# Two buffers each for the x and h rows of a node tile in the first layer of a graph network

### What is the reference?

```python
h = jnp.maximum(_layernorm(x, axis=-1), 0.0)
act_self = h @ W_self
support = h @ W_neighbor
gathered = support[edge_src] * edge_weight[:, None]
act_neighbor = jax.ops.segment_sum(gathered, edge_dst, num_segments=N_NODES)
x = x + act_self + act_neighbor + bias
```

### What was edited?

The x and the h rows of a tile get two buffers each, with a semaphore for each pair. The load of a tile waits for the tile two back, not one back, to have been added up (`tile_x1`). The second h buffer and the transposed tile `hT` move to a free part of the tensor mlp. VectorE waits for the load itself before it adds the bias. Behind the loop, the load of the first of the last four tiles is issued ahead of the last radial rows.

```diff
--- before.py
+++ after.py
@@ -450,7 +450,9 @@
         A = flat23[:, 0:HB * WG].rearrange("p (h w) -> p h w", w=WG)
         rows_1 = flat23[:, 6664:10760].rearrange("p (s k d) -> p s k d", s=2, k=8)
         r3_1 = flat23[:, 10760:11784].rearrange("p (s n) -> p s n", s=2)
-        xt_in, ht_in, hT = (flat23[:, 11784 + k * D:11784 + (k + 1) * D] for k in range(3))
+        xt_in = [flat23[:, 11784 + k * D:11784 + (k + 1) * D] for k in range(2)]
+        ht_in = [flat23[:, 11784 + 2 * D:11784 + 3 * D], mlp[:, 2048:2048 + D]]
+        hT = mlp[:, 2048 + D:2048 + 2 * D]
         r1 = mlp[:, 0:512]
         r2 = mlp[:, 512:1536].rearrange("p (s n) -> p s n", s=2)
         attr = mlp[:, 1536:1792].rearrange("p (s n) -> p s n", s=2)
@@ -498,8 +500,9 @@
         z1_ready, r1_ready, z2_ready, r2_ready, z3_ready, r3_ready = (
             edge_sem(n) for n in ("z1_ready", "r1_ready", "z2_ready", "r2_ready", "z3_ready", "r3_ready"))
         r3_stored = [edge_sem(f"r3_stored{b}") for b in range(2)]
-        tile_in, tile_tp, tile_ht, tile_self, tile_xb, tile_x1, x1_stored = (
-            edge_sem(n) for n in ("tile_in", "tile_tp", "tile_ht", "tile_self", "tile_xb", "tile_x1", "x1_stored"))
+        tile_in = [edge_sem(f"tile_in{b}") for b in range(2)]
+        tile_tp, tile_ht, tile_self, tile_xb, tile_x1, x1_stored = (
+            edge_sem(n) for n in ("tile_tp", "tile_ht", "tile_self", "tile_xb", "tile_x1", "x1_stored"))
         group_in, group_step, group_f, group_tp, group_cols = (
             edge_sem(n) for n in ("group_in", "group_step", "group_f", "group_tp", "group_cols"))
         column_step = edge_sem("column_step")
@@ -543,11 +546,11 @@
                     sp.wait_ge(z1_ready, turn - 1)
                     sp.dma_start(attr[:, b, :], row_of(attr16, w)).then_inc(attr_in[b], 16)
 
-                def load_tile(t, turn, n=P):
-
-                    sp.wait_ge(tile_x1, turn)
-                    sp.dma_start(xt_in[0:n, :], x[ds(t * P, n), :]).then_inc(tile_in, 16)
-                    sp.dma_start(ht_in[0:n, :], h_tab[ds(t * P, n), :]).then_inc(tile_in, 16)
+                def load_tile(t, b, turn, n=P):
+
+                    sp.wait_ge(tile_x1, turn - 1)
+                    sp.dma_start(xt_in[b][0:n, :], x[ds(t * P, n), :]).then_inc(tile_in[b], 16)
+                    sp.dma_start(ht_in[b][0:n, :], h_tab[ds(t * P, n), :]).then_inc(tile_in[b], 16)
 
                 def load_group(g, turn):
 
@@ -574,14 +577,14 @@
                                 load_attr(k * VU + (m + 3), (m + 3) % 2, pz * NU + k * VU + (m + 3))
                             if i + 1 in TILED:
                                 n = TILED.index(i + 1) + 1
-                                load_tile(k * len(TILED) + n, pz * NTR + k * len(TILED) + n)
+                                load_tile(k * len(TILED) + n, n % 2, pz * NTR + k * len(TILED) + n)
                             if i == S_FROM:
                                 load_group(k + 1, pz * NG + k + 1)
                     for e in range(LEFT):
+                        t = NTR - LEFT + e
+                        load_tile(t, t % 2, pz * NTR + t, P if t < NTR - 1 else NLAST)
                         if e == 0:
                             load_attr(NU - 1, (NU - 1) % 2, pz * NU + (NU - 1))
-                        t = NTR - LEFT + e
-                        load_tile(t, pz * NTR + t, P if t < NTR - 1 else NLAST)
                     sp.sem_inc(settled1, 1)
 
             @block.gpsimd
@@ -675,8 +678,8 @@
                         act.dma_start(edge_i[r * GC:(r + 1) * GC, :], src[0:GE].rearrange("(c e) -> c e", e=P)).then_inc(group_in, 16)
                     act.dma_start(edge_w[2 * GC:3 * GC, :], weight[0:GE].rearrange("(c e) -> c e", e=P)).then_inc(group_in, 16)
                     act.dma_start(edge_d[GC:2 * GC, :], dst[0:GE].rearrange("(c e) -> c e", e=P)).then_inc(group_in, 16)
-                    act.dma_start(xt_in, x[0:P, :]).then_inc(tile_in, 16)
-                    act.dma_start(ht_in, h_tab[0:P, :]).then_inc(tile_in, 16)
+                    act.dma_start(xt_in[0], x[0:P, :]).then_inc(tile_in[0], 16)
+                    act.dma_start(ht_in[0], h_tab[0:P, :]).then_inc(tile_in[0], 16)
                     act.wait_ge(z1_ready, pz * NU + 1)
                     act.dma_start(attr[:, 0, :], row_of(attr16, 2)).then_inc(attr_in[0], 16)
                     nc.scalar.activation(r1, ps[:, ZA, :], ACT.Silu).then_inc(r1_ready, 1)
@@ -806,12 +809,12 @@
                     if i == U - 1:
                         pe.sem_inc(dense_done, 1)
 
-                def tile_a(turn, n=P):
-
-                    pe.wait_ge(tile_in, turn * 32 + 32)
+                def tile_a(s, half, turn, n=P):
+
+                    pe.wait_ge(tile_in[s], (pz * ((NTR + 1 - s) // 2) + half) * 32 + 32)
                     pe.wait_ge(tile_x1, turn)
                     for b in range(2):
-                        mm = nc.tensor.transpose(tile_ps[:, b * P:b * P + n], ht_in[0:n, b * P:(b + 1) * P], ident[0:n, 0:n])
+                        mm = nc.tensor.transpose(tile_ps[:, b * P:b * P + n], ht_in[s][0:n, b * P:(b + 1) * P], ident[0:n, 0:n])
                     mm.then_inc(tile_tp, 1)
 
                 def tile_b(turn, n=P):
@@ -835,7 +838,7 @@
                     first(1, pz * (NU // 2), pz * NU)
                     second(pz * NU)
                     pe.wait_ge(group_cols, pz * NG + 1)
-                    tile_a(pz * NTR)
+                    tile_a(0, 0, pz * NTR)
                     pe.wait_ge(r1_ready, pz * NU + 2)
                     tile_b(pz * NTR)
                     with pe.Fori(0, NPER) as k:
@@ -859,7 +862,8 @@
                                 if j == 0 and i in TILED:
                                     if TILED.index(i) == 0:
                                         pe.wait_ge(group_cols, pz * NG + k + 1)
-                                    tile_a(tile)
+                                    n = TILED.index(i) + 1
+                                    tile_a(n % 2, k * (len(TILED) // 2) + n // 2, tile)
                                 if j == 0 and HIS[i]:
                                     dense(k, i)
                                 if j == 0 and i == S_FROM + 2:
@@ -887,7 +891,7 @@
                         if e == 0:
                             pe.wait_ge(group_cols, pz * NG + NG)
                         n = P if e < LEFT - 1 else NLAST
-                        tile_a(tile, n)
+                        tile_a((NTR - LEFT + e) % 2, (NTR - LEFT + e) // 2, tile, n)
                         sums(use, k9, e, 1)
                         tile_b(tile, n)
                     pe.sem_inc(settled1, 1)
@@ -987,20 +991,25 @@
                     nc.vector.tensor_tensor(cols[:, 4, :], cols[:, 4, :], cols[:, 3, :], ALU.subtract).then_inc(group_cols, 1)
                     dve.wait_ge(group_cols, turn + 1)
 
-                def tile_ht_copy(turn, n=P):
+                def tile_ht_copy(turn, b, uses, n=P):
 
                     dve.wait_ge(tile_tp, turn + 1)
                     dve.wait_ge(tile_self, turn)
                     nc.vector.tensor_copy(hT.rearrange("p (b n) -> p b n", b=2)[:, :, 0:n],
                                           tile_ps.rearrange("p (b n) -> p b n", b=2)[:, :, 0:n]).then_inc(tile_ht, 1)
-                    nc.vector.tensor_tensor(xt_in[0:n, :], xt_in[0:n, :], bias_sb[0:n, :], ALU.add).then_inc(tile_xb, 1)
-
-                def tile_out(turn, n=P):
+                    dve.wait_ge(tile_in[b], uses * 32 + 32)
+                    nc.vector.tensor_tensor(xt_in[b][0:n, :], xt_in[b][0:n, :], bias_sb[0:n, :], ALU.add).then_inc(tile_xb, 1)
+
+                def tile_out(turn, b, n=P):
 
                     dve.wait_ge(tile_self, turn + 1)
                     dve.wait_ge(x1_stored, turn * 16)
                     dve.wait_ge(tile_xb, turn + 1)
-                    nc.vector.tensor_tensor(x1o[0:n, :], xt_in[0:n, :], tile_ps[0:n, :], ALU.add).then_inc(tile_x1, 1)
+                    nc.vector.tensor_tensor(x1o[0:n, :], xt_in[b][0:n, :], tile_ps[0:n, :], ALU.add).then_inc(tile_x1, 1)
+
+                def x_use(half, b):
+
+                    return pz * ((NTR + 1 - b) // 2) + half
 
                 def bases(n):
 
@@ -1021,9 +1030,9 @@
                     hot(start, pz * R1, 0, 0, 1)
                     group_rows(pz * NG)
                     group_columns(pz * NG)
-                    tile_ht_copy(pz * NTR)
+                    tile_ht_copy(pz * NTR, 0, x_use(0, 0))
                     chunk_one(0, 0, fresh=True)
-                    tile_out(pz * NTR)
+                    tile_out(pz * NTR, 0)
                     with dve.Fori(0, NPER) as k:
                         for i in range(U):
                             u = start + (k * U + i)
@@ -1044,13 +1053,14 @@
                                         hot(u + 1, use_next, k, i + 1, j)
                                 if j == 0:
                                     if i in TILED:
```

(10 more changed lines are left out.)

### What does the profiler show before the change?

The page is one execution under the profiler, slowest core; times in us unless marked ns, Lnnn a source line. Parts: engine busy times, 40 slices in busy tenths (PEclk is TensorE's granted clock), DMA queues, the critical chain, the costliest instruction groups (busy, mean ns, idle before and its releaser), DMA issues. The chain is left out here.

```text
span 4056.7 us, 87619 instructions
## 1 busy us (share of the span) xinstructions
PE 3675.2 (91%) x23420; PEld 2848.1 (70%) x23420; DVE 2899.7 (71%) x7504; ACT 2102.0 (52%) x6864; POOL 2809.9 (69%) x2936
## 2 busy tenths in 40 slices
PE   4999999999999999889999999999999999999974
PEld 3878877877877887776666666666666666666654
DVE  7675575576566567367888888888888888888866
ACT  5454354354345345265555555555555555555532
POOL 6777777777777777617777777777777777777702
PEclk9999999999999999999999999999999999999987
DMA  7555555555455555474555555555555455555423
GB/s 224 156 166 151 147 166 150 146 165 155 143 164 157 148 153 162 129 267 130 133 133 132 133 133 134 133 132 133 133 133 132 132 133 132 134 134 132 129 80 115
DMA packets 491309, 587.92 MB, mean 145 GB/s; under 512 B 247997, under 2 KB 345905, under 8 KB 490306
## 3 DMA queue, kind: packets, MB, share of 16 engines
q0 software_dynamic: 139312, 378.46, 34.5%
q1 hardware_dynamic: 314714, 146.43, 12.8%
q10 hardware_dynamic: 37020, 59.89, 4.1%
HBM read 492.38 MB, written 92.12 MB: 144 GB/s over the span
## 5 line engine op out<-in xcount | busy, mean ns | idle before, releaser
L1136 POOL DMA_INDIRECT work<-up_tab,work x1616 | 1540.0, 953 | 496.3 <-issue 454.6
L1419 ACT ACTIVATE work<-work 128x64 f32<-128x64 f32 x4848 | 1201.3, 334 | 835.7 <-DMA work<-up_tab,work 835.7
L598 POOL DMA_INDIRECT acc<-h_tab,rec_sb x1264 | 1196.8, 947 | 476.4 <-issue 414.0
L1447 PE MATMUL ps<-mlp,work 128*128 128x128 f32 x3232 | 763.5, 318 | 147.0 <-DVE work L1492 137.5
L1447 PEld LDWEIGHTS ps<-mlp,work 128*128 128x128 f32 x3232 | 494.4, 192 | 472.4 <-issue 297.4
L1434 PE MATMUL ps<-m_diag,work 128*128 128x512 f32 x1616 | 809.8, 625 | 9.4 <-DMA work<-r_tab 9.4
L783 PEld LDWEIGHTS ps<-work,acc 128*128 128x128 f32 x5056 | 634.2, 192 | 152.2 <-issue 128.0
L783 PE MATMUL ps<-work,acc 128*128 128x128 f32 x5056 | 650.6, 276 | 13.6 <-DVE work L909 13.6
L1450 PE MATMUL ps<-mlp,work 128*128 128x32 f32 x3232 | 630.3, 277 | 0.0
L1449 PE MATMUL ps<-mlp,work 128*128 128x32 f32 x3232 | 498.2, 236 | 0.0
L1450 PEld LDWEIGHTS ps<-mlp,work 128*128 128x128 f32 x3232 | 494.0, 193 | 0.0
(11 more groups left out here) (235 smaller groups left out, 4272.5 us busy)
## 6 DMA issues: line engine op xcount, KB each, us to landing
r_tab<-acc ACTq DMA_DIRECT2D x202, 256.0 KB
work<-r_tab SPq DMA_DIRECT2D x202, 256.0 KB
work<-up_tab,work POOLq DMA_INDIRECT x1616
acc<-h_tab,rec_sb POOLq DMA_INDIRECT x1264
mlp<-in_edge_attr SPq DMA_DIRECT2D x199, 64.0 KB
h_tab<-work SPq DMA_DIRECT2D x10, 640.0 KB, 7.6
work<-x_tab SPq DMA_DIRECT2D x1, 6400.0 KB, 21.2
x_tab<-mlp ACTq DMA_DIRECT2D x48, 128.0 KB
```

The costliest lines, as they stand in the source:

```text
L598: pool.indirect_dma_start(out=rows_1[:, s, q, :], out_offset=None, in_=h_tab, in_offset=bass.IndirectOffsetOnAxis(ap=rec_i[:, i, q:q + 1], ...
L1136: pool.indirect_dma_start(out=rows_g[:, s, q, :], out_offset=None, in_=table, in_offset=bass.IndirectOffsetOnAxis(ap=idx[:, s, q:q + 1], a ...
L1419: last = nc.scalar.activation(x1s[:, j, v, g, :], rows_g[:, s, q, (v + 1) * C:(v + 2) * C], ACT.Copy, scale=sh[:, s, a:a + 1])
L1447: nc.tensor.matmul(bank[:, 0:4 * W], pair[:, 2, :], hot[:, 1:5, :].rearrange("p a w -> p (a w)"), start=(g == 0), stop=False)
```

### What were the times without the change?

| | |
|---|---|
| median of 3 runs | 4062.06 us (4059.81 to 4067.56) |
| the profiled execution | 4058.82 us, its span 4056.7 us |
| mean granted clock of TensorE over the span | 0.979 |
| busy share of the span: TensorE, its weight loads, VectorE, ScalarE, GpSimd | 91%, 70%, 71%, 52%, 69% |
| TensorE busy from 250 to 1600 us | 1295.40 of 1350 us |
| TensorE busy from 1700 to 1720 us | 10.94 of 20 us |

### What was predicted before the run?

TensorE sets the loop's pace; behind it the last tile's load chain holds up the next stage. About 7.3 us of wait, 1.7 and 0.6 us of clock sum to about 9.5 us, giving 4053.0 us, between 4048 and 4059.

### Did it help?

About level: a run takes 0.21% less time than it did.

| | before | changed |
|---|---|---|
| median of 20 runs each | 4067.61 us (4059.81 to 4071.55) | 4058.01 us (4050.84 to 4061.11) |
| the profiled execution, its span | 4058.82 us, 4056.7 us | 4050.84 us, 4048.8 us |
| TensorE busy, 250 to 1600 us | 1295.40 us | 1295.97 us |

The ratio of the changed kernel to the one before is 0.9979, with a 95% interval of 0.9972 to 0.9985: faster by 0.21%, which of 4067.61 us is 8.5 us (6.1 to 11.4). The medians are 9.6 us apart.

What follows compares the result with a forecast made beforehand.

Steps and rivals of the forecast that it cites:

- The main cause: Four tiles behind the loop: asking for the last tile sooner removes about 7.3 us of TensorE's wait; the loop gives nothing.
- Nothing else on the path changes: End of the first layer's loop to the next stage: apart from the last tile's transfer beside the gathers, the path stays unchanged.
- the sum of about 9.5 us: Tail behind the loop: about 7.3 us less wait, 1.7 us on the 16 products, about 0.6 on the self product.
- slow down by up to 2 us beside the last gathers: Last tile's load behind the loop: now running beside the last gathers, its transfer may take 2 us longer.
- The clock's terms: Products behind the last tile's wait: a shorter gap keeps the clock up, saving 1.7 us there, about 0.6 on the self product.
- The rival that the shape of the transfer was the cause: Last tile's 106-row load: in two pieces it lands in 3 to 5 us, wait under 3 us, about 4060 us; no chance given.

### What the forecast had right, and which of its steps failed

**The main cause was named rightly.** The forecast was that the loop gives nothing and that the gain is the last tile's wait. In the kernel before, TensorE stood 7.97 us for that tile's 106 rows, which were asked for only when the tile ahead had been added up. With the change they are asked for 7.35 us sooner, counted from the end of the loop's last dense product, and their transposes wait for nothing. With the two-back loads left to the last four tiles alone the kernel took 4056.0 us where the one before took 4064.2 (ratio 0.9982, 0.9973 to 0.9991); with them in the loop alone it took 4061.1 (0.9992, 0.9983 to 1.0002), and the wait was there again at 7.70 us. In the traces of before and after the loop itself differs by 0.08 us in 1606.

**"Nothing else on the path changes" failed.** The forecast took 7.3 us off the wait: the last tile lands some 1.4 us after the sums ahead of it, and nothing else is waited for. What it left out is that the last gathers of the last unit land only some 4 us ahead of the point where the tile had landed. GpSimd begins a gather each 1.25 us (0.95 us of work and 0.30 us between), so eight gathers take 10 us, while a unit of the tail takes TensorE 6 to 8 us. The last gather was issued by 1705.01 us in the kernel before and by 1706.55 with the change, both times 28.0 us after the end of the loop's last dense product: asking for the tile sooner does not move it. Before, the 8 us wait for the tile hid its landing. With the change the second half of the last sums began at 1710.94 us, released by that landing. Counted from the end of the loop this is 32.38 us in place of 36.83, so 4.45 us were saved where the forecast had some 7.3. The 2.9 us between them are what is missing from the sum of about 9.5 us: the tail grew shorter by 6.57 us.

**What the last tile's transfer did beside the gathers.** The forecast let the tile's landing slow down by up to 2 us beside the last gathers. Its last packets moved between 1707 and 1708 us, some 10 us after the request, as before; what came later were the gathers. The first four of the last unit landed 4.7 us after the fourth was issued, and TensorE stood 2.02 us for them. Before the change the sums did not wait 3.5 us after that issue, and with the change and the tile in pieces of 96 and 10 rows not even 2.8 us after it. So the waiting came with the tile's long transfer and went with it. It cost the end nothing: the sums that it held up and the transposes were done at about 1709.8 us, and the last gathers landed 1.16 us later.

**The clock's terms had the right size, but not for the reason given.** The forecast gave 1.7 us for the 16 sums behind the gap and 0.6 us for the product behind them, since a shorter gap should leave the clock up. They took 3.66 and 1.60 us before and 2.05 and 1.03 us after: 1.6 and 0.6 us saved. But the clock did not stay up. The granted clock fell to 0.50, the 1.2 GHz level, after the change too, behind the wait for the first gathers: 0.74 from 1706 to 1708 us and 0.50 from 1708 to 1710. The 16 sums there took 3.17 us, not 1.95, in time that the last gathers' landing covered. When these landed, TensorE had run those sums and the transposes, and the clock was rising again: 0.91 from 1710 to 1712. That it was up in time was luck. With the change and the tile in two pieces TensorE stood 4.75 us without a break up to the same landing, the clock was at 0.50 behind it, and the last sums and the product took 3.78 and 1.65 us: 2.35 us more. The two parts, 4.45 us of an earlier start and 1.6 + 0.6 us behind it, make 6.6 us, against the 6.57 us by which the tail grew shorter.

**The absolute time was off by the starting point.** The forecast of 4053.0 us was counted down from 4062.06, the median of three runs. Over 20 runs the kernel before has 4067.61 us, and the changed one 4058.01, 5.0 us above the forecast and close to the upper end of its range (4048 to 4059). The measured gain of 0.21% (0.15 to 0.28%) is as large as the forecast 0.22%, but it would be wrong to read that as the sum being right: the traces show 6.57 us in the tail. The 8.5 us of the medians (6.1 to 11.4) are compatible with that. Where the rest of them would lie no trace shows; the stages behind the tail, which the change leaves alone, differ by some 6 us between the profiled executions.

**The rival that the shape of the transfer was the cause.** The last tile has 106 rows, and before the change its landing took 9.97 us where the 128-row tile ahead took about 3.6. Asked for in pieces of 96 and 10 rows at the old place, it landed in 7.01 us, the tail grew shorter by 2.9 us (44.75 us, not 47.63), and the kernel took 4062.5 us against 4064.2 (ratio 0.9995, 0.9986 to 1.0004). So the shape was about 3 us of the landing there, less than half of what asking sooner gives, and too little to stand out in the medians. The Trainium skill, in "DMA: Bandwidth & Descriptors", section "Why a DMA increments its semaphore by 16 and not by 1", states that a transfer runs on the largest number of engines up to 16 that divides the slowest dimension of both its sides; by that rule 106 rows use two. This case's trace agrees: at the end of the landing 0.13 of 16 engines was busy, which is 2.1, and with the two pieces that stretch was gone, with 0.86 to 0.93 in its place.

**What stays open.** That the last gathers set the end after the change is shown by the waits, and by the run in which the tile came sooner still: with the change and the two pieces the transposes did not wait, but the second half of the sums stood 4.75 us for gathered rows and began 32.80 us after the end of the loop, not sooner than the 32.38 of the one piece; the tail took 43.81 us and the kernel 4062.0 us. What the landing of the last gathers consists of is not shown. It came 4.4 us after the last issue ended with the change and 4.8 us with the two pieces as well, while the profile has the 16 DMA engines at 0.93 and 1.08 busy from 1708 to 1710 us; no run took a part of that load away, and none issued the gathers sooner. Why the kernel with the two-back loads in the loop alone has a median 3.15 us below the one before is not shown either; its tail is as long as before (47.95 us), and the interval of its ratio includes no change.

### What carries over to other kernels?

The second buffer paid nothing in the loop, which hardly ever waited for its loads, and paid where the loop ends: look at the tail, where the work between a request and its use runs out. Before a wait is booked as a gain, ask for every other transfer on the path when it was issued and when it could land at the earliest; the second latest is the floor, and a long wait hides it. A last, odd tile is worth a look of its own, by the rows of its landing and not by those of its neighbours.

### What did the runs show that was not expected?

A transfer that arrives sooner can go with a longer time. With the change and the last tile in two pieces, two waits of 2.02 and 1.16 us became one of 4.75 us, the last sums and the product ran at the 0.50 clock (3.78 and 1.65 us, not 2.05 and 1.03), and the tail took 43.81 us, not 41.06; the time was 4062.0 us against the 4056.0 us of the kernel with the two-back loads in the tail alone, whose tail took 41.32 us. With one piece and with two the last gathers landed at nearly the same point (32.38 and 32.80 us after the end of the loop), so most of the 2.75 us between these tails, 2.35 us of it, lies in the slower sums and product behind the wait: in these two traces, whether the idle time came in one stretch or two mattered more than when the tile arrived.
